# Layer 0 of two cross-attention layers: the slots of VectorE's statistics for a batch's last two context tiles

### What is the reference?

```python
def _L0_xattn_ref(query, key, value, wq, bq, wk, bk, wv, bv, wo, bo, ln1_g, ln1_b, ...):
    qn = _layer_norm(query, ln1_g, ln1_b)
    kn = _layer_norm(key, ln1_g, ln1_b)        # key is value is the context
    vn = _layer_norm(value, ln1_g, ln1_b)
    Q = (qn @ wq + bq).reshape(B, Sq, H, HD)
    K = (kn @ wk + bk).reshape(B, Sk, H, HD)
    V = (vn @ wv + bv).reshape(B, Sk, H, HD)
    scores = jnp.einsum('bqhd,bkhd->bhqk', Q, K) / jnp.sqrt(jnp.float32(HD))
    attn = jax.nn.softmax(scores, axis=-1)
    out = jnp.einsum('bhqk,bkhd->bqhd', attn, V).reshape(B, Sq, E)
    x = query + out @ wo + bo
    y = jax.nn.gelu(_layer_norm(x, ln2_g, ln2_b) @ w1 + b1, approximate=False)
    return x + y @ w2 + b2
```

### Which lines change?

In layer 0 the statistics of context tile 4 move from slot 16 to slot 13, and those of tile 5 from slot 16 to slot 14. The other entries stay. In VectorE's order within a slot the statistics stand behind the taking and splitting of maxima and ahead of the placing of maxima, the copies and the evacuation of projections.

```diff
         self.k_hi = {3: 0, 5: 1, 9: 2, 11: 3}
         self.k_lo = {4: 0, 6: 1, 10: 2, 12: 3}
-        self.stat = {0: [0], 5: [1], 11: [2, 3], 16: [4, 5]}
+        self.stat = {0: [0], 5: [1], 11: [2, 3], 13: [4], 14: [5]}
         self.var_t, self.row_t = 17, 20
         self.c_hi = {0: 0, 1: 1, 6: 2, 7: 3, 16: 4, 17: 5}
         self.c_lo = {1: 0, 2: 1, 7: 2, 8: 3, 17: 4, 18: 5}
```

### What does the profiler show before the change?

One profiled execution on the slowest core, in us unless ns is written; L12 is line 12 of the kernel. 1 busy time (PEld: TensorE's weight loads), 2 busy tenths in 40 slices (PEclk: granted clock), 3 DMA queues, 4 the chain that ended last, 5 costly groups with the idle time before them and its releaser, 6 DMA issues.

```text
span 1516.0 us, 31432 instructions
## 1 busy us (share of the span) xinstructions
PE 1392.6 (92%) x12804; PEld 876.5 (58%) x12804; DVE 879.6 (58%) x1567; ACT 685.6 (45%) x1319; POOL 457.8 (30%) x504
## 2 busy tenths in 40 slices
PE   5889899999999768999899999999999999999996
PEld 3446656656656444544455666666666666666654
DVE  5857767777767565823534455554544455545564
ACT  3446656566556444521123444444444444444431
POOL 3304556556556662120000121211121112121222
PEclk9989999999999887999999999999999999999999
DMA  6327334344335105214342321423342322423320
GB/s 205 118 59 170 103 104 113 101 118 103 95 103 161 28 22 189 84 57 143 123 124 61 87 66 40 106 68 99 68 107 52 78 67 56 108 65 91 96 72 30
DMA packets 120188, 141.73 MB, mean 93 GB/s; under 512 B 51821, under 2 KB 94317, under 8 KB 117997
## 3 DMA queue, kind: packets, MB, share of 16 engines
q1 hardware_dynamic: 120045, 139.74, 33.6%
HBM read 63.52 MB, written 22.18 MB: 57 GB/s over the span
## 4 chain that ended last, share of the span: by engine, by line
PE 45%; DVE 3%; issue 1%; ACT 1%; POOL 0%; POOLq 0%; ACTq 0%; DVEq 0%
PE attn_p_proj L1049 16%; PE attn_p_proj L1044 14%; PE attn_p_max L1069 3%; PE attn_p_sc L1249 2%; PE attn_p_sc L1100 2%; PE attn_p_sc L1099 2%; PE attn_p_pv L1128 1%; PE attn_p_proj L1189 1%; PE attn_p_pv L1127 1%; PE attn_p_pv L1129 1%; DVE attn_nmax L1566 1%; PE attn_p_max L1189 1%; DVE attn_knat L1599 1%; ACT attn_probs L1359 1%; ACT attn_knat L1388 0%
## 5 line engine op out<-in xcount | busy, mean ns | idle before, releaser
L1566 DVE TENSOR_REDUCE attn_nmax<-attn_p_max 100x1 f32<-100x722 f32 x256 | 231.9, 906 | 176.1 <-PE attn_p_max L1069 173.7
L763 POOL TENSOR_TENSOR attn_probs<-kernel_w_first,attn_probs 128x400 f16<-128x400 f32 x96 | 90.6, 944 | 672.2 <-ACT attn_probs L1359 672.2
L1049 PE MATMUL attn_p_proj<-kv_w_v,attn_ctxT 128*128 128x512 f16 (+1 forms) x1152 | 264.3, 379 | 0.0
L763 POOL TENSOR_TENSOR attn_probs<-attn_p,attn_probs 128x400 f16<-128x400 f32 x192 | 204.1, 1069 | 191.6 <-ACT attn_probs L1359 190.8
L1044 PE MATMUL attn_p_proj<-attn_ctxT,kv_w_k 128*128 128x361 f16 x1536 | 249.1, 317 | 4.1 <-DVE attn_knat L1599 3.5
L1349 ACT ACTIVATE kernel_w_first<-attn_p_sc,attn_score_bias 128x400 f32<-128x400 f32 x192 | 113.5, 591 | 308.0 <-PE attn_p_sc L1100 307.9
L1044 PEld LDWEIGHTS attn_p_proj<-attn_ctxT,kv_w_k 128*128 128x128 f16 x1536 | 144.6, 97 | 88.6 <-DVE attn_knat L1599 9.7
L1349 ACT ACTIVATE attn_p<-attn_p_sc 128x400 f32<-128x400 f32 x192 | 96.3, 502 | 186.7 <-PE attn_p_sc L1096 179.8
L1049 PEld LDWEIGHTS attn_p_proj<-kv_w_v,attn_ctxT 128*128 128x128 f16 (+1 forms) x1152 | 110.2, 101 | 111.1
L1049 PE MATMUL attn_p_proj<-l_w_v,attn_ctxT 128*128 128x512 f16 (+1 forms) x576 | 145.3, 407 | 0.4 <-ACT attn_p L1505 0.4
L1044 PE MATMUL attn_p_proj<-attn_ctxT,kernel_w_first 128*128 128x361 f16 x768 | 131.3, 322 | 4.5 <-DVE attn_kscaled L1595 4.5
(11 more groups left out here) (232 smaller groups left out, 2578.7 us busy)
## 6 DMA issues: line engine op xcount, KB each, us to landing
kv_w<-attn_knat SPq DMA_DIRECT2D x128, 180.5 KB, 3.3
attn_kstack<-attn_knat SPq DMA_DIRECT2D x192, 90.2 KB, 2.2
ctx_turned<-attn_ctxT SPq DMA_DIRECT2D x8, 1444.0 KB, 8.5
attn_ctxT<-ctx_turned SPq DMA_DIRECT2D x8, 1444.0 KB, 7.7
attn_kstack_b<-attn_knat SPq DMA_DIRECT2D x64, 180.5 KB, 3.6
attn_c<-in_ctx_dram SPq DMA_DIRECT2D x38, 256.0 KB, 2.8
kv_w_v<-in_L_xattn_w_dram SPq DMA_DIRECT2D x7, 1024.0 KB, 5.4
q_parts<-attn_probs SPq DMA_DIRECT2D x16, 200.0 KB, 2.4
```

What stands on the lines that cost most here:

```text
L763: eng.tensor_tensor(probs[:r, g % 2, 1, t, :HG * SQ], p32[:r, t % 3, :], probs[:r, g % 2, 0, t, :HG * SQ], ALU.subtract).then_inc(p_lo_mad ...
L1049: last = pe.matmul(bank[:r, :], ctxT[:, cpar, ca, k, P * t:P * t + r], w_v[:, wa, k, c0:c0 + E], **flags)
L1566: dve.tensor_reduce(nmax[:SQ, hh:hh + 1], p_max[:SQ, :, :HALF], AX.XY, ALU.max, negate=True).then_inc(max_made, 1)
```

### How fast was the old version?

| | |
|---|---|
| time, median of 3 runs | 1518.97 us (1518.16 to 1521.44) |
| profiled execution: time, span | 1517.76 us, 1516.0 us |
| mean granted TensorE clock | 0.968 |
| TensorE matmul busy | 1392.6 us (92%) |
| VectorE busy | 879.6 us (58%) |
| ScalarE busy | 685.6 us (45%) |
| GpSimd busy | 457.8 us (30%) |

### Did it help?

The kernel now needs 1.1% less time.

The changed kernel took 1502.68 us (median of 4 runs, 1500.82 to 1505.31) against 1520.2 us before: a ratio of 0.9892, with a 95% interval of 0.987 to 0.9913. Timed once more beside the experiments it took 1503.42 us (median of 6 runs, 1502.25 to 1515.29) against 1517.44 us, 0.9915 (0.9886 to 0.9943). The span of the profiled execution went from 1516.0 to 1502.4 us, TensorE's busy time from 1392.6 to 1383.5 us though it has the same instructions, and the mean granted clock from 0.968 to 0.974.

What follows compares the result with a forecast made beforehand. The prediction took TensorE to bound layer 0's unit of work. The shorter wait (10 us) alone gave 1509 us, with the clock (15 us) 1494 us; it forecast 1496 us, between 1491 and 1510.

Steps and rivals of the forecast that it cites:

- First term: Layer 0, the 7 us behind the fourth head group's stalled scores: clock mostly stays up, returning most of 15 us.
- Second term: Layer 0, first scores of the fourth head group: TensorE's wait for placed maxima shrinks in six units, 10 us in all.
- strongest way to slower: Context tiles land too late for the fourteenth slot, delaying projection banks: two extra us in each of six units, 1521 us.

### Why was the prediction right, and where its sum was too large?

**The main cause.** The first scores of the fourth head group wait for VectorE to place the row maxima in the query operand. In slot 16 VectorE did the statistics of two context tiles ahead of that, though TensorE needs none of them there. With these moved, TensorE stands idle at this point for 0.48 us instead of 2.19 in each of six units (a unit is layer 0's work on one batch), and its clock no longer falls to 1.2 GHz behind it, in six of six units of one profiled execution and in five of six of another. The changed kernel took 1502.7 us against 1520.2 us, and 1503.4 against 1517.4 us in a second timing; in the profiled executions a unit takes 53.0 us instead of 56.5. With the same statistics done once more in the freed slot, the kernel took 1522.1 us against 1519.0. With them put one slot later than before, behind the placing, it took 1502.9 us against 1517.4, so what counts is that nothing stands ahead of the placing, and not that the statistics are ready earlier. The prediction, 1496 us, counted on the shorter wait and on the clock; both came, and the time is 6.7 us above it, as both terms were too large and the first unit gained nothing.

**The two parts.** The prediction gave the idle time 10 us and the clock 15 us, in six units alike: 1.7 and 2.5 us a unit. With the statistics left in place and TensorE busy with products of no use while it waits, the kernel took 1508.4 us against 1519.0 us, with a granted clock of 1.00 behind the wait where it had been 0.76 and 0.51: the clock is worth something by itself, and it was the idle time that cost it. In that kernel a unit takes 54.4 us, so the clock accounts for 2.1 us of a unit and the shorter idle time for the other 1.4 (these are profiled executions; the medians, 10.6 us apart, give the clock 1.8 us in each of six units). The page "TensorE: Matmul & The Clock Gate" of the Trainium skill says in "What's actually happening" that "the default state is throttled, and activity releases the throttle"; the useless products, with which the clock stayed at 1.00 and the kernel got shorter, agree with it.

**First term too large: the clock.** The prediction multiplied the missing clock by the whole 7 us behind the wait, 0.24 x 7 and 0.48 x 7, as if TensorE had been busy throughout. It was busy for 5.9 and 6.3 of these 7 us. With the busy times the same sum gives 2.2 us a unit, near the 2.1 us measured, where the prediction had 2.5. That the waits in between do not get longer at half clock is argued from this, not shown by itself.

**Second term too large: the idle time.** The prediction took 1.83 us a unit from ahead of the scores, less 1 us in all for the context transposes right behind them, which wait for VectorE's half of a tile (the lower of its two float16 parts): 1.7 us a unit. The idle time ahead of the scores did fall by 1.71 us. But that ahead of the transposes grew from 0.42 to 0.82 us, so the idle time at this place went from 2.61 to 1.30 us, 1.3 us less. In the rows of both kernels VectorE does its half right after the placing; what changed is its length and its start. It took 1.02 us instead of 0.74, in all six units: it now starts 0.48 us after the start of an operation of GpSimd, where it was 0.74 us, and in both kernels it ends 0.54 or 0.55 us behind the end of that operation. It also waited 0.15 us for ScalarE's half. That GpSimd's operation is the cause fits these times, but no run took it away to show it. With that tile split earlier, and the loads issued earlier, the wait of the transposes is gone and the kernel took 1493.8 us against 1517.4 us.

**What was missed: the first unit.** The prediction's strongest way to slower was that the tiles land too late for the earlier slots. That happened, in one unit of six. The loading queue is late there; VectorE stood 3.40 and 2.01 us for the two tiles and TensorE 2.6 us for VectorE, and behind this wait the clock fell as it had behind the other: twelve products took 4.25 us there and 2.75 us in a later unit. From its second placing of maxima to its last (a unit has four) the first unit got 1.2 us longer, where the sum had 4.2 us shorter. With the loads issued earlier this stretch took 28.2 us instead of 32.4; in the profiled execution 2.6 us of wait and 1.5 us of slower products make up 4.1 of these 4.2 us. One unit of the trace was read, a settled one, and its slack was taken for that of all.

**The account of the two profiled spans.** They differ by 13.6 us: the five later units gain 17.6 us, the first loses 1.2, all behind it gains 0.5, and 3.3 us were lost ahead of the first unit's second placing, where the two kernels do the same work. That point lies at 137.4 and at 140.3 us in two executions of one and the same other kernel, so 3.3 us are about the scatter between executions. The medians are 17.5 us apart in the first timing and 14.0 in the second.

**What stays open.** The early loads alone should have saved the 4 us of the first unit. In the profiled execution of 1499.7 us they do; their medians, 1505.9 and 1506.2 us, are no better than the changed kernel's 1503.4. In the profile of a slower execution the clock is at 0.76 in five units with the same waits, 0.48 and 0.82 us. The mean granted clocks agree: 0.976 and 0.973 in the two executions below 1500 us, 0.970 to 0.972 in the ten others, all of 1504.9 us or more. So the lower clock goes with the longer time in all twelve; why the early loads meet it more often than the changed kernel (0.974 to 0.976 in nine of ten executions) was not settled.

### What carries over to other kernels?

A list of work per slot has an order within the slot: put what another engine waits for first, and look for the other engine's longest wait, not for its busy share. Price a wait of TensorE with the clock behind it, which here was worth more (2.1 us) than the idle time won back (1.4 us). Before work moves to an earlier slot, check the landing of its inputs in the first pass through the loop too, not only in a settled one.

### What did the hardware show that was not expected?

The clock's answer to equal waits is not fixed. With waits of 0.48 and 0.82 us at the same place it stayed at 1.00 in all six units of one execution and fell to 0.76 in five of six in another of the same kernel; with 1.34 us ahead of the scores (and 0.4 ahead of the transposes) it fell in four of six; with 0.48 us alone it fell in none. Each of these counts is from one profiled execution.

Small operations of VectorE can take several times their usual time beside GpSimd. The variance over 128x6 took 0.16 us in the kernel whose wait was filled, and 0.92 us in the changed kernel, where it lies beside an operation of GpSimd of 0.98 us and ends within 0.03 us of it; VectorE's half of the tile, with two operands in SBUF, took 1.02 us in the changed kernel. It took 0.74 us in the kernel whose wait was filled and 0.68 us at other places of the same units. Filled wait:

```profile
264.45 0.74 DVE L1542 TENSOR_TENSOR attn_cparts<-attn_c,attn_cparts 128x512 f16<-128x512 f32 x1
265.11 0.16 DVE L1536 TENSOR_SCALAR attn_var<-attn_mv 128x6 f32<-128x6 f32 x1
```

The page "SBUF — State Buffer" of the Trainium skill, in "SBUF: two separate sides", has VectorE and GpSimd share a pair of ports that one of them holds for a whole instruction, when VectorE's operation has two inputs in SBUF and GpSimd's reads SBUF, or when VectorE's is in a mode that uses both ports. The durations fit this; whether the variance, with its one input, is in such a mode is not shown, and no run here took GpSimd's operation away.
